# Rotary self-attention in a fused layer on one core: projection tiles with half the dimensions of two heads, partner rows by DMA, zero-padded keys

### What does this kernel compute?

```python
def _L0_ffn_ref(x, ...):                       # S = 64 tokens per row, 64 rows, D = 256
    h = rmsnorm(x, ln1_w)
    q, k, v = h @ wq, h @ wk, h @ wv           # 16 query heads, 4 key heads of 128
    q, k = rmsnorm(q, qnorm_w), rmsnorm(k, knorm_w)
    def rope(t):                               # the first 64 of 128 dimensions rotate
        rot, pas = (t[..., :RD], t[..., RD:])
        rot = rot * cos + rotate_half(rot) * sin
        return jnp.concatenate([rot, pas], axis=-1)
    q, k = (rope(q), rope(k))
    scores = jnp.einsum('bhqd,bhkd->bhqk', q, k) / np.sqrt(DH)   # causal, softmax
    ...
    x1 = res + o @ wo
    return x1 + moe                            # 8 experts of width 128, two chosen

x = x + _L0_xattn_ref(_layernorm(x), ctx, ...)  # cross-attention, 16 heads
x = x + _L0_ffn_ref(_layernorm(x), ...)
```

### What was edited?

Each projection tile of self-attention now takes half the dimensions of two heads: the rotating halves of two heads, or the plain halves of the same two. Of the ten banks of queries and keys five rotate, on all 128 partitions, and five don't. The partner rows (swapped halves) come by four DMAs per bank on SyncE's queue in place of ScalarE's copies. VectorE makes the cosine product and GpSimd the sine product and the sum. Keys are stored with zeros in the other head's half, so a score matmul has 128 columns in place of 64. The product that spreads the row factors stands behind the first half of the values' product, the value projections follow directly on the last pair, ScalarE's list is put in another order, and prob has one buffer.

```diff
+ROT_BANKS = (0, 2, 3, 6, 7)
+ROTS = len(ROT_BANKS)
+PLAIN_BANKS = (1, 4, 5, 8, 9, 10, 11)
+PLAIN = len(PLAIN_BANKS)
+CLEARS = 2
+SWAP_DMAS = 4
+POW_MEAN = 2048.0
...
+def q_bank(j):
+    b = j - KPAIR
+    return b // 4, b % 2, b // 2 % 2
...
-        k_blocks = sb("k_blocks", [P, K_BLOCKS, S])
-        kT = k_blocks[:].rearrange("p (u h b) c -> p u h (b c)", u=2, h=4)
-        prob = sb("prob", [P, 2, NPAIR, 2, S])
+        keys = sb("keys", [P, 4096])
+        keys_z = keys[:].rearrange("p (u a x m t) -> p u a x m t", u=2, a=KPAIR, x=2, m=2)
+        keys_x = keys[:, 0:2 * GTOK].rearrange("p (u t) -> p u t", u=2)
+        Wk_raw, Wv_raw = keys[:, 0:1024], keys[:, 1024:2048]
+        wk_raw, wv_raw = keys[:, 512:1536], keys[:, 1536:2560]
+        prob = sb("prob", [P, NPAIR, 2, S])
...
+        def split_views(name, dst, src, by_row=False):
+            if name == "wk":
+                d = dst.rearrange("p (x a r c) -> p x a r c", x=2, a=KPAIR, r=2)
+                s_ = src.rearrange("p (a r x c) -> p x a r c", x=2, a=KPAIR, r=2)
+                return [(d[:, i], s_[:, i]) for i in range(2)]
...
+            def swap(g, gi, slot, m):
+                s, par = att[SELF], swap_slot(slot, m)
+                sp.wait_ge(s["rot_ev"], ROTS * g + m + 1)
+                sp.wait_ge(s["rotated"], CLEARS + ROTS * g + m + 1 - 2)
+                for r in range(2):
+                    v = k_rows(slot, 0, r) if m == 0 else q_pair(slot, 2 * (ROT_BANKS[m] - KPAIR))[r * RD:(r + 1) * RD]
+                    to = partner[r * RD:(r + 1) * RD, par]
+                    to = (to.rearrange("p (a t) -> p a t", a=KPAIR) if m == 0
+                          else to.rearrange("p (b h c) -> p b h c", h=2, c=S))
+                    for a, b in ((0, HALF), (HALF, 0)):
+                        sp.dma_start(to[a:a + HALF], v[b:b + HALF]).then_inc(s[f"swap{par}"], 16)
...
+                    ahead = g + (2 if t % 2 else 1)
+                    if ph == SELF and is_there(ahead, GROUPS):
+                        slot = (t // GT + (2 if t % 2 else 1)) % 2
+                        for m in (range(3) if t % 2 else range(3, ROTS)):
+                            swap(ahead, it + (0 if t == 0 else 1), slot, m)
...
             def second_work(ph, g):
                 s = att[ph]
                 if ph == CROSS:
                     for j in range(4, 8):
-                        project_pair(ph, g, j, W_q, 2 * j * HD)
+                        project_pair(ph, g, j)
                     return
                 for j in range(4, 8):
-                    project_pair(ph, g, KPAIR + j, W_q, 2 * j * HD)
+                    project_pair(ph, g, KPAIR + j)
+                for i in range(GT):
+                    project_v(g, KPAIR + NPAIR + i, i)
+            def spread_factors(g):
+                s = att[SELF]
                 pe.wait_ge(s["factors"], g + 1)
                 for i in range(GT):
-                    last = mm(b_misc[:, GTOK + i * P:GTOK + (i + 1) * P], ones_f[:], diag[:, i, :], start=True)
+                    last = mm(b_misc[:, GTOK + i * P:GTOK + (i + 1) * P], mean_f[:], diag[:, i, :], start=True)
...
-                    pe.wait_ge(s["rotated"], ROTS * (g + 1))
+                    pe.wait_ge(s["rotated"], CLEARS + ROTS * (g + 1))
+                    wait_read(pe, g, KPAIR + NPAIR - 1)
                     pe.wait_ge(s["k_scaled"], g + 1)
...
-                        last = mm(dst[:, j * S:(j + 1) * S],
-                                  qT[:, slot, tok // S, 2 * j:2 * j + 2, :].rearrange("p h c -> p (h c)"),
-                                  k_blocks[:, own, :], start=False)
+                        q_two = qT[:, slot, tok // S, 2 * j:2 * j + 2, :].rearrange("p h c -> p (h c)")
+                        if ph == CROSS:
+                            last = mm(dst[:, j * S:(j + 1) * S], q_two, keys_x[:, slot, tok:tok + S], start=False)
+                            continue
+                        kp, ip, x_ = q_bank(KPAIR + j)
+                        last = mm(dst[:].rearrange("p (a r e c) -> p a e r c", a=KPAIR, r=2, e=2)[:, kp, ip],
+                                  q_two, keys_z[:, slot, kp, x_, :, tok:tok + S], start=False)
...
                 prob_v(ph, n, t, 0)
+                if ph == SELF and t % 2 == 0 and is_there(ahead, GROUPS):
+                    spread_factors(ahead)
                 if type(n) is not int or n > 0:
                     project_out(ph, n - 1, 1)
...
-                is_k = j < KPAIR
-                h = 2 * j if is_k else 2 * (j - KPAIR)
                 for i in range(2):
-                    dst = (k_pair if is_k else q_pair)(slot, h)[:, :, i, :]
...
+                    if j >= KPAIR:
+                        col = 2 * (j - KPAIR) + i
+                        last = copy(qT[:, slot, :, col, :],
+                                    src[:, i * GTOK:(i + 1) * GTOK].rearrange("p (b c) -> p b c", c=S),
+                                    scale=qk_w[:, col:col + 1])
+                        continue
+                    col = H + 2 * j + i
+                    for r in range(2):
+                        rows = slice(r * RD, (r + 1) * RD)
+                        last = copy(keys_z[rows, slot, i, j, r, :], src[rows, i * GTOK:(i + 1) * GTOK],
+                                    scale=qk_w[rows, col:col + 1])
+                if j < KPAIR:
                     need(act, s["squares_ps"], g)
-                    last = nc.scalar.activation(k_sq[:, j], src, ACT.Square)
...
+                    last = nc.scalar.activation(k_sq[:, j], src, ACT.Square, scale=2.0)
+                last.then_inc(s["rot_ev" if j in ROT_BANKS else "proj_ev"], 1)
...
                 if t % 2:
+                    exps(ph, n + 1, t1, 0)
                     read_gram(ahead)
-                    read(0, 1, 2)
-                    exps(ph, n + 1, t1, 0)
-                    read(3)
                     exps(ph, n + 1, t1, 1)
-                    read(4)
...
+                    read(*range(KPAIR + 4))
                 else:
                     read(6, 7)
                     exps(ph, n + 1, t1, 0)
                     read(8)
                     exps(ph, n + 1, t1, 1)
                     read(9)
-                    swap(7)
...
+                    for i in range(GT):
+                        read_v(ahead, slot, i)
+                u_high(ph, n, 0)
+                u_high(ph, n, 1)
...
-            def turn(g, slot, js):
+            def turn(g, gi, slot, ms):
                 s = att[SELF]
-                for j in js:
...
+                for m in ms:
+                    dve.wait_ge(s[f"swap{swap_slot(slot, m)}"], 16 * SWAP_DMAS * swap_uses(gi, slot, m))
+                    if m == 0:
+                        for r in range(2):
+                            v = k_rows(slot, 0, r).rearrange("p a (b c) -> p a b c", c=S)
+                            last = tt(v, v, cos_t[r * RD:(r + 1) * RD].unsqueeze(1).unsqueeze(1).to_broadcast(
+                                [RD, KPAIR, 2 * GT, S]), ALU.mult)
+                    else:
+                        v = q_pair(slot, 2 * (ROT_BANKS[m] - KPAIR))
+                        last = tt(v, v, cos_t[:].unsqueeze(1).unsqueeze(1).to_broadcast([P, 2 * GT, 2, S]), ALU.mult)
+                    last.then_inc(s["turned"], 1)
             def k_scale(g, slot):
                 s = att[SELF]
                 dve.wait_ge(s["rkb_ps"], g + 1)
-                dve.wait_ge(s["rotated"], ROTS * g + KPAIR)
-                tt(kT[:, slot], kT[:, slot], b_misc[:, GTOK:2 * GTOK].unsqueeze(1).to_broadcast([P, KVS, GTOK]),
-                   ALU.mult).then_inc(s["k_scaled"], 1)
+                dve.wait_ge(s["rotated"], CLEARS + ROTS * g + 1)
+                for r in range(2):
+                    rows = slice(r * RD, (r + 1) * RD)
+                    v = keys_z[rows, slot, :, :, r, :].rearrange("p a x t -> p (a x) t")
+                    last = tt(v, v, b_misc[rows, GTOK:2 * GTOK].unsqueeze(1).to_broadcast([RD, 2 * KPAIR, GTOK]), ALU.mult)
+                last.then_inc(s["k_scaled"], 1)
...
                 if ph == SELF and there:
-                    turn(ahead, slot, range(1, 2) if t % 2 else range(7, 8))
+                    turn(ahead, gi, slot, range(2) if t % 2 else range(3, ROTS))
+                    if t % 2 == 0:
+                        v_low(ahead, slot)
                 if ph == CROSS and t % 2 == 0 and is_there(ahead + 1, GROUPS):
                     norm_group(ahead + 1, 1 - slot, it + 2)
                 u_low(ph, n, 0)
-                if ph == SELF and there and t % 2 == 0:
-                    turn(ahead, slot, range(8, 9))
+                if ph == SELF and there:
+                    if t % 2:
+                        turn(ahead, gi, slot, range(2, 3))
+                    else:
+                        k_scale(ahead, slot)
                 before_ = (t - 1) % STEPS, it - (1 if t == 0 else 0)
                 ch = None
                 if type(n) is not int or n > 0:
```

(160 more changed lines are left out.)

158 lines of the change are left out of this document (46 added, 112 removed).

### What did one profiled run look like?

How to read it: one execution, slowest core, us unless ns; L and a number is a source line. 1 busy time by engine, 2 the same in 40 slices (tenths; PEclk the granted TensorE clock), 3 DMA queues, 4 the chain that set the end, 5 groups by cost and what they waited for, 6 DMA issues and landing times.

```text
span 1964.2 us, 35579 instructions
## 1 busy us (share of the span) xinstructions
PE 1788.2 (91%) x12177; PEld 1599.9 (81%) x12177; DVE 1447.9 (74%) x3067; ACT 915.7 (47%) x1853; POOL 741.2 (38%) x575
## 2 busy tenths in 40 slices
PE   6899999999999957998888898888889897999998
PEld 6788898988888757887777897777789786888887
DVE  4467776776776866777787877788787786777776
ACT  4343444434444444555455555545545544444443
POOL 0011111101111155544455554445555432666565
PEclk8899999999999977998888998998899898999999
DMA  4001010110100400000000000000000022111200
GB/s 160 1 25 39 25 35 24 37 32 27 37 24 28 145 11 1 9 17 9 18 16 8 16 16 16 8 16 16 8 16 16 11 59 90 33 33 33 64 12 22
DMA packets 60248, 59.49 MB, mean 30 GB/s; under 512 B 4152, under 2 KB 58768, under 8 KB 59664
## 3 DMA queue, kind: packets, MB, share of 16 engines
q1 hardware_dynamic: 60176, 58.55, 9.6%
HBM read 41.75 MB, written 16.78 MB: 30 GB/s over the span
## 4 chain that ended last, share of the span: by engine, by line
PE 65%; DVE 20%; ACT 6%; issue 6%; POOL 1%; DMA 1%; DVEq 0%; ACTq 0%; SPq 0%; POOLq 0%
PE b_proj L423 22%; PE b_out L423 16%; PE b_score L423 14%; PE b_pv L423 8%; DVE mask_rot L1358 3%; PE b_pv L632 2%; ACT qT L835 2%; ACT mask_rot L835 2%; DVE U L1173 2%; DVE qT L1356 2%; DVE rs_t L236 1%; DVE rs_t L237 1%; ACT prob L946 1%; DVE rs_y L234 1%; DVE rs_t L1222 1%
## 5 line engine op out<-in xcount | busy, mean ns | idle before, releaser
L423 PE MATMUL b_proj<-hT,weights 128*128 128x256 f32 x3456 | 438.5, 287 | 8.0 <-ACT qT L835 6.4
L423 PEld LDWEIGHTS b_proj<-hT,weights 128*128 128x128 f32 x3456 | 425.4, 194 | 11.8 <-ACT qT L835 7.0
L423 PE MATMUL b_out<-weights,U 128*128 128x512 f32 (+1 forms) x2048 | 397.1, 347 | 3.3 <-DVE summed L1324 3.3
L423 PEld LDWEIGHTS b_out<-weights,U 128*128 128x128 f32 x2048 | 315.0, 190 | 78.1 <-issue 15.7
L1605 POOL TENSOR_TENSOR prob<-prob,sm 128x512 f32<-128x512 f32 x128 | 139.1, 1108 | 510.1 <-DVE sm L1294 392.9
L423 PEld LDWEIGHTS b_score<-k_blocks,qT 128*128 128x128 f32 x2048 | 251.5, 194 | 4.3
L423 PE MATMUL b_score<-k_blocks,qT 128*128 128x64 f32 x2048 | 246.2, 274 | 0.0
L1173 DVE TENSOR_TENSOR U<-b_pv,U 128x512 fp32r<-128x512 f32 x256 | 164.8, 685 | 106.5 <-ACT U L835 105.2
L1630 POOL TENSOR_TENSOR qT<-qT,mask_rot 64x512 f32<-64x512 f32 x128 | 180.4, 1409 | 136.6 <-DVE mask_rot L1358 135.4
L835 ACT ACTIVATE U<-b_pv 128x512 fp32r<-128x512 f32 x256 | 139.5, 596 | 140.3 <-PE b_pv L423 139.6
L835 ACT ACTIVATE mask_rot<-qT 32x512 f32<-32x512 f32 x224 | 140.8, 629 | 58.7 <-DVE mask_rot L1358 55.5
(11 more groups left out here) (158 smaller groups left out, 2759.9 us busy)
## 6 DMA issues: line engine op xcount, KB each, us to landing
xin<-in_x_dram SPq DMA_DIRECT2D x16, 256.0 KB, 2.8
res<-in_x_dram SPq DMA_DIRECT2D x16, 256.0 KB, 2.8
x_scratch<-summed SPq DMA_DIRECT2D x32, 128.0 KB, 1.7
y_scratch<-ln_out SPq DMA_DIRECT2D x32, 128.0 KB, 1.9
xin<-y_scratch SPq DMA_DIRECT2D x16, 256.0 KB, 2.8
res<-y_scratch SPq DMA_DIRECT2D x16, 256.0 KB, 2.8
y_scratch<-summed SPq DMA_DIRECT2D x32, 128.0 KB, 1.8
k_blocks<-y_scratch SPq DMA_DIRECT2D x8, 512.0 KB, 4.9
```

The costliest lines, as they stand in the source:

```text
L423: return nc.tensor.matmul(dst, lhsT, rhs, start=start, stop=stop, skip_group_check=True)
```

### How fast was the old version?

| | before |
|---|---|
| median time | 1969.61 us (1968.97 to 1969.64, 3 runs) |
| profiled execution: its own time | 1966.17 us |
| profiled execution: span | 1964.2 us |
| TensorE busy | 1788.2 us (91%) |
| TensorE weight loads | 1599.9 us (81%) |
| VectorE busy | 1447.9 us (74%) |
| ScalarE busy | 915.7 us (47%) |
| GpSimd busy | 741.2 us (38%) |
| mean granted TensorE clock | 0.943 |
| 950 to 1450 us, inside self-attention: TensorE idle before work | 34.0 us behind VectorE (9 waits), 19.4 us behind ScalarE (9 waits) |

### Faster or slower?

Change in run time: +1.4%.

The changed kernel takes 1996.81 us (median of 4 runs, 1993.25 to 2001.16), the kernel before 1969.29 us measured beside it: the ratio is 1.0141, with a 95% interval of 1.0129 to 1.0154. It is slower by 27.5 us, where 40 us less had been forecast.

The account below looks back on a forecast made before the run. TensorE was taken to set self-attention's pace, stopping once per group. Some 50 us from VectorE's earlier chain and perhaps 10 from less low clock, against 15 and 5 us of costs, gave about 40 us less: 1929 us, range 1885 to 1966.

Parts of the forecast that it names:

- The sum: Self-attention's gains and costs added up: about 40 us less, 1929 us, range 1885 to 1966.
- the partner DMAs, their order on one queue and the regrouped weights: Cost term in self-attention for the new transfers and weight layout: perhaps 5 us in all.
- the other side: Odd step: third rotating bank's late rows hold VectorE before output products; 5 us per group, near 2010 us; slower 0.17.
- The even step's stop does not go with the moved product: Even step: moving the factors' product alone only shifts TensorE's idle time to the wait for a bank ScalarE empties.
- VectorE's chain starts earlier: Self-attention: three sine products leave ahead of VectorE's row-factor chain, about 3.4 us per group, some 50 us over sixteen groups.
- Score matmuls with 128 columns: Self-attention scores: wider weight loads cost at most 1 us a tile, likelier half, 15 us in all.

### Why was the prediction wrong?

**Main cause.** The new rotation puts a wait for a late transfer ahead of work that TensorE needs. Self-attention runs in even and odd steps, one tile of 128 tokens each, and VectorE works through its list in order. In each odd step VectorE stands 6.7 us at the partner rows (the swapped halves, fetched by DMA) of the third of the five rotating banks. Behind that wait in its list is the output sum that frees TensorE's output bank. So TensorE stops for 5.6 us, and in the step shown the product behind the stop takes 4.8 us in place of 3.1, at a granted clock of 0.60 in place of 1.00. With VectorE's one cosine product put behind the output sum and nothing else moved, the changed kernel took 1888.95 us in place of 1996.81; with a buffer of its own for those rows, and VectorE's order as it was, 1880.62 us. Either takes the odd step from 36.0 us to 28.2 us. With that wait out of the way the change is 4% faster than the kernel before (1968.06 us beside these runs).

**The step that failed.** The sum let the odd step cost nothing, apart from 5 us in all for the partner DMAs, their order on one queue and the regrouped weights. The prediction did name the way to lose (the third bank waits for the first one's sum on GpSimd, then for a transfer, with VectorE held before the next output work), at 5 us per group, and the runs show just this mechanism. But it was put down as the other side, and was kept out of the sum without a reason. The order of the work stood in the code: the squares and the softmax ahead of the rotation on GpSimd, then a product, two sums, four transfers and a landing. In the trace after, these end at 1004.2 us, while the output sum had its input near 998.9 us.

Measured, the odd step grew by 10.1 us. The wait is 7.8 us of it, which is what either repair gives back (36.0 to 28.2 us); in the step shown 5.6 us of that are the stop and 1.7 us the slow matmuls behind it. The other 2.3 us (28.2 against 25.9) stay in both repaired kernels. Of them 2.0 us are two new waits of TensorE for ScalarE's squares (1.18 and 0.86 us), each of which now follows on four copies of key halves. That the 2010 us named for the other side lie near the measured 1996.81 us is in part luck: it had both the loss in the odd step (5 us) and the gain in the even step (about 4 us, measured 8.1) too small, and the two errors offset each other.

**The even step's stop does not go with the moved product.** The prediction said that moving the product of the row factors would only turn TensorE's wait for the factors into a longer wait for a bank. Right: in the kernel before with only that product moved, the time stayed (ratio 1.0001), and TensorE waited 7.1 us for ScalarE's copy in one piece.

**VectorE's chain starts earlier.** The gain was to come from VectorE's chain of small operations for the row factors, which starts earlier when three sine products ahead of it are gone. Right and too small: they were taken as 3.4 us. The traces show the chain's start 3.9 us closer to the step's start, and another 3.9 us from a term that was missing: the chain itself is 4.6 us long in place of 8.5, and no GpSimd operation runs beside it. Before, four small operations of 0.16 to 0.17 us took 1.1 to 1.2 us each and ended when a GpSimd operation ended. The stop is closed, and the value matmuls also ran at the full clock, 2.9 us in place of 5.5. The even step lost 8.1 us, where the sum had about 4. That these two terms closed the stop, and that the missing one is due to GpSimd, is read from the traces; neither was run by itself. The Trainium skill's page "SBUF — State Buffer", section "Who interferes with whom", says that a VectorE instruction with two SBUF inputs contends with a GpSimd instruction that reads SBUF, and that what they contend for is locked exclusively. The trace agrees for three of the four, with 1.11 to 1.18 us; the fourth (rs_y<-rs_v, 1.16 us) has one input, and that sentence of the page does not cover it.

**Score matmuls with 128 columns.** The bound was at most 1 us a tile, half of that likely. Measured: 16 of them take 1.95 us in place of 1.89, 0.12 us for a tile's 32, 4 us in all, so the 15 us taken for it were too many. The 16 weight loads beside them take 1.97 us with 64 columns and with 128, which fits the prediction's reading that they set the price.

**Partner DMAs, their order and the regrouped weights.** Taken as 5 us. The order of the partner DMAs is where the loss above lies. For the rest no steady cost is shown ahead of the first step's transposes: these start at 766.2 us before, 770.6 us after, and 766.5 and 762.6 us in the two repaired kernels. From the last step's transposes to the end the three kernels with the change take 3.6 to 4.7 us longer than the kernel before.

### What carries over to other kernels?

Before a product is moved behind a transfer, follow that transfer back to the first operation that must end before it can be issued (a free buffer counts as one), add the durations, and compare the end with the time at which the next entry in the same engine's list is wanted. If it comes later, put the waiting entry last in the step, or give it a buffer; either was worth over 100 us here. Small operations of VectorE that take several times their usual length are to be looked at beside GpSimd's timeline before their number is blamed.

### What did the runs show of the hardware?

- In the kernel before, a VectorE operation on 2 to 8 elements per partition, 0.16 to 0.17 us with no GpSimd operation beside it, took 1.1 to 1.2 us where a GpSimd operation on SBUF ran, and ended with it. VectorE's sums with one input from PSUM kept their 0.68 to 0.69 us there: two at 1024.73 us took 1.29 us together, beside a GpSimd operation of 1.29 us that began at 1024.78 us, as did two at 1019.52 us with none beside them.
- A transfer of 64 KB from 32 partitions to 32 others held SyncE's issue for 0.6 us and landed 2.0 us after its issue began; a store of 128 KB held it for 0.37 us. So the four transfers of one bank took 2.5 us to issue, longer than one takes to land. The Trainium skill's page "DMA: Bandwidth & Descriptors", section "Anatomy of one DMA — SWDGE (gpsimd) path", gives about 2.0 us as the fixed part of a transfer issued from GpSimd; these were issued from SyncE, a path which that figure is not given for, and their 1.99 us, with the moving of 64 KB in it, lie close to it.
- Between 850 and 1350 us the granted TensorE clock was 0.92 before, 0.94 after, and 1.00 in both kernels that took the long stop away: short waits of about 1 us, of which these kept three per group, did not bring it down.
